# A two-layer graph attention kernel: the output summed in a tile of its own by ScalarE and GpSimd, the first layer norm applied on GpSimd, two VectorE steps reordered

## The chip, the cores and the metric

One core of a Trainium2 chip runs the whole kernel. The metric is the device time of one execution in microseconds (us). The time given for a kernel is the median of several executions; the profile is of one further execution.

## The reference, cut to what matters

For each of 32 graphs of 256 nodes with 512 features there are two pre-normed graph attention layers:

```
h = maximum(layernorm(x), 0)
q, k, v = h @ Wq + bq, h @ Wk + bk, h @ Wv + bv          # 16 heads of 32
attn = softmax(where(adj == 0, -inf, q k^T * scale))     # per head, 256 x 256
x = x + (attn v) @ Wo + bo

h = maximum(layernorm(x), 0)
alpha = maximum((h @ wq1) (h @ wk1)^T, 0) * (adj != 0)
alpha = softmax(alpha, axis=nodes)
x = x + alpha @ (h @ weight)
```

Everything is float32. The kernel makes each large product of three float16 products: every operand is split into a high half (the value rounded to float16) and a low half (the value less the high half), and hi*hi, hi*lo and lo*hi are summed in PSUM.

## The kernel before, in words

**The sweep.** `sweep` calls `body(t, ...)` for t = -1 to 32. One call does graph `t`'s first attention (its 16 heads, one per step), the second layer of graph `p = t - 1`, and the front of graph `n = t + 1` (transposed input, first q/k products, first value half). The table `DENSE` lists which dense products stand in which of the 16 steps, and `ROLE` says for which of the three graphs each is. The order of the work is written out by hand, for each engine a queue of its own; the engines meet in semaphores only. The calls t = 2 to 29 are one hardware loop.

**A step on TensorE** (`body` of the tensor block): `turn(s)` transposes the exponentials of head s through PSUM (L425), `scores(s + 2)` makes q k^T of the head after the next (L410), `weigh(s - 1)` multiplies by the values (L443, L445), and then come the step's dense products (L360) and dense transposes (h1 L478, h2 L484, ot L510).

**The same step elsewhere.** VectorE (`body` at L957) subtracts for the low half of the turned exponentials (`turned_low`, L800), sums two heads' outputs in every second step (`sum_parts`, L811 to L813), masks the scores of head s + 2 (`mask`, L792), and then makes the low halves of the dense products (`dense_low`). ScalarE (L678) copies the turned tile to float16 (`turned_high`, L598), takes the exponentials of head s + 1 (L588), and makes the high halves of the dense products. GpSimd (L1087) divides the heads by their sums (`norm_heads`, L1081), adds the output bias to the residual (L1101), turns the adjacency into masks (L1110, L1119) and works out the first layer norm's reciprocal deviation in 15 small instructions (L1063 to L1071).

**The ring.** Dense results go through three PSUM banks in turn. A product may start when the earlier user of its bank is released; `RELEASE` names the semaphore for each. For `av0` and `av1` (alpha times the values, the last product of a graph) it is `final`, for `v1` it is `lo["v"]`, and `h1_0` follows `v1` in its bank, `h1_1` follows `h2_0`, and `g0` follows `h2_1`.

**The output.** `dense_low` of VectorE computes `x1 = av * undo_final + x1` in place for each half (L930) in steps 13 and 14 and raises `final`. SyncE, at the end of its body, waits for `final` of graph p and stores `x1` (L345); at the top of the next body it issues the two adjacency loads (L328, L332), and then the 16 transfers of head group 1 (`stack_heads`, L318), which wait for the low half of `qk1` from step 15. Four transfers serve one head; heads 4 to 7 are group 1, and `scores(4)` stands in step 2. ScalarE, at the top of its body, waits for `stored` of the graph before (L683), since the load of the next `x1` (L684) overwrites what is stored, and then goes on with `turned_high(0)`. `x1` is `out_bias` richer after GpSimd's L1101 in step 1.

**The first layer norm.** `first_stats` (L826) takes the statistics of the tile `xa` in steps 7 and 9, GpSimd's `reciprocal_deviation` follows in step 9, and VectorE's `normalise(0, ...)` (L859) rewrites `xa` in step 12. TensorE transposes it in step 6 of the next body (L478). The second layer norm is VectorE's alone (L846 to L859, steps 4 and 5).

**The second softmax.** Its low half `e_lo` (L951) is made on VectorE at the start of step 13, from the SBUF tiles `work` and `e_hi`; `av0`'s product in step 13 waits for it. `hw1`'s low half (L913) stands at the end of step 12.

Of the kernel before, what the change touches and what calls it, by code (L numbers as in the profile page):

```python
# [6 lines left out]
P = 128  # L7
# [14 lines left out]
NSTEPS = (3 + 4 * NEWTON_ROUNDS, 2 + 3 * NEWTON_ROUNDS)  # L22
# [48 lines left out]
AL_STEP = step_of("al")  # L71

STATS1, VAR1, NORM1 = (7, 9), 9, 12
VAR2, NORM2 = 4, 5

X1_STEP, KEEP_STEP, FAR_STEP = 1, 3, 10

# [39 lines left out]
def two_layers(nc, x, adj, adj_t, wq, wk, wv, wo, bq, bk, bv, bo, w1, wq1_t, wk1_t, out):  # L117
# [10 lines left out]
    with ctx:  # L128
# [6 lines left out]
        def sem(name):  # L135
# [28 lines left out]
        x1 = sb("x1", [P, QT, DIM], f32)  # L164
        adj_in = sb("adj_in", [P, QT, NODES], i32)
# [33 lines left out]
        rstd = [sb(f"rstd{n}", [P, QT], f32) for n in (1, 2)]  # L199
        newton = [sb(f"newton{n}", [P, 3, QT], f32) for n in (1, 2)]  # L200
# [37 lines left out]
        far_ok = sem("far_ok")  # L238
# [15 lines left out]
                   "av0": (final, 2, 0), "av1": (final, 2, 1),  # L254
# [45 lines left out]
        def _(sp):  # L300
# [22 lines left out]
            def body(t, prev, cur, nxt, later):  # L323
# [19 lines left out]
                if prev:  # L343
                    sp.wait_ge(final, count(p, 2, 1))
                    sp.dma_start(out_v[p, :, :, :], x1[:]).then_inc(stored, 16)  # L345
# [229 lines left out]
        def _(act):  # L575
# [26 lines left out]
            def dense_high(name, b):  # L602
# [48 lines left out]
                elif name.startswith("g"):  # L651
                    act.wait_ge(mm["g"], count(b, 2, k))
                    if started(b - 1):
# [3 lines left out]
                                         ACT.Copy).then_inc(hi["g"], 1)  # L657

# [19 lines left out]
            def body(t, prev, cur, nxt, later):  # L678
                p, n = t - 1, t + 1
                present = {-1: prev, 0: cur, 1: nxt}  # L680
                if prev:
                    if started(p - 1):
                        act.wait_ge(stored, count(p - 1, 16, 15))  # L683
# [30 lines left out]
        def _(dve):  # L714
# [141 lines left out]
            def normalise(which, src, dst, b):  # L856
                dve.wait_ge(nstep[which], count(b, NSTEPS[which], NSTEPS[which] - 1))
                for q in range(QT):
                    nc.vector.tensor_scalar(dst[:, q, :], src[:, q, :], meanvar[which][:, q, 0:1],  # L859
                                            rstd[which][:, q:q + 1], ALU.subtract, ALU.mult  # L860
                                            ).then_inc(normed[which], 1)
# [6 lines left out]
            def dense_low(name, b):  # L868
# [59 lines left out]
                elif name.startswith("av"):  # L928
                    dve.wait_ge(mm["av"], count(b, 2, k))
                    nc.vector.scalar_tensor_tensor(out=x1[:, k, :], in0=src[:],  # L930
                                                   scalar=undo_final[:, 0:1], in1=x1[:, k, :],
                                                   op0=ALU.mult, op1=ALU.add).then_inc(final, 1)
# [24 lines left out]
            def body(t, prev, cur, nxt, later):  # L957
                p, n = t - 1, t + 1
                present = {-1: prev, 0: cur, 1: nxt}
                for s in range(HEADS):  # L960
                    if prev and s == NORM2:
                        normalise(1, x1, work, p)
                    if prev:
                        second_softmax(s, p)
                    if cur:
# [190 lines left out]
```

## Time and profile before

| what | value |
|---|---|
| median of 3 executions | 1924.84 us (1921.4 to 1926.27) |
| the profiled execution, its own time | 1918.12 us |
| its span, first to last instruction | 1916.3 us |
| TensorE matmul busy | 1779.5 us (93%) |
| VectorE busy | 1620.9 us (85%) |
| ScalarE busy | 1087.8 us (57%) |
| GpSimd busy | 452.0 us (24%) |
| mean granted TensorE clock | 0.990 of full speed |

Engines in the rows: PE is TensorE's matmul, PEld its weight load (beside PE), DVE VectorE, ACT ScalarE, POOL GpSimd, SP SyncE; a q behind a name is the engine's instruction queue when it issues a transfer. Tiles carry the program's names without digits, so `x` is `x1` and `h_hi` may be `h1_hi` or `h2_hi`. The matmuls are pipelined: each lasts longer than the distance to the next.

### The profile page before, as it was taken

To read this page: it belongs to the slowest core of one execution; us is meant where nothing else is said; L and a number is where in the kernel's file an instruction comes from. 1 tells how busy PE (TensorE), PEld (TensorE's weight loads), DVE (VectorE), ACT (ScalarE), POOL (GpSimd) and SP (SyncE) were. 2 spreads that over 40 slices of the span, in tenths; PEclk is the share of its full clock that TensorE was granted. 3 is DMA by queue.
4 is the path that set the end of the run, shared out by engine and by line. 5 is a ranking of instruction groups with operands and counts; after the bars stand their busy time and mean duration, and the time that the engine had idled before them with its cause. 6 is when DMAs were issued, how large, how long until landed. Compare 5 with 4: busy or idle time off the path is not lost.

```text
span 1916.3 us, 53466 instructions
## 1 busy us (share of the span) xinstructions
PE 1779.5 (93%) x16817; PEld 1404.2 (73%) x16817; DVE 1620.9 (85%) x4904; ACT 1087.8 (57%) x2381; POOL 452.0 (24%) x1190
## 2 busy tenths in 40 slices
PE   3789999999999999999999999999999999999986
PEld 2557777777777777777777777777777777777763
DVE  5688888988888898888888888888888888888884
ACT  2356555656565555656566565656565656656551
POOL 1022221222122222222122222212221222222111
PEclk9899999999999999999999999999999999999998
DMA  3412122222222222222222221222222222222121
GB/s 109 139 53 77 50 84 81 81 70 78 74 58 80 84 69 78 79 59 74 79 86 67 79 79 51 82 82 71 79 79 68 65 78 85 68 79 79 44 58 39
DMA packets 195401, 142.48 MB, mean 74 GB/s; under 512 B 36000, under 2 KB 167072, under 8 KB 195360
## 3 DMA queue, kind: packets, MB, share of 16 engines
q1 hardware_dynamic: 178224, 108.93, 19.9%
q10 hardware_dynamic: 17136, 33.03, 5.5%
q8 instruction: 22, 0.36, 0.1%
q14 instruction: 19, 0.16, 0.0%
HBM read 57.94 MB, written 16.78 MB: 39 GB/s over the span
## 4 chain that ended last, share of the span: by engine, by line
PE 50%; DVE 28%; issue 8%; DMA 6%; ACT 5%; SPq 1%; ACTq 1%; DVEq 1%; POOL 0%; POOLq 0%
PE ring L360 34%; PE turned L425 6%; DVE probs L792 6%; DMA out_dram<-x 5%; ACT probs L588 3%; PE score L410 3%; DVE probs_t_lo L800 3%; DVE x L930 2%; DVE val L891 2%; PE ring L478 2%; PE pv L443 2%; DVE work L859 2%; DVE o_sum L813 2%; DVE xa L859 2%; DVE e_lo L951 1%
## 5 line engine op out<-in xcount | busy, mean ns | idle before, releaser
L598 ACT ACTIVATE probs_t_hi<-turned 128x512 f16<-128x512 f32 x512 | 304.7, 595 | 371.5 <-PE turned L425 336.9
L588 ACT ACTIVATE probs<-probs,least 128x256 f32<-128x256 f32 x1024 | 461.3, 503 | 10.8 <-DVE least L792 10.8
L792 DVE CUSTOM_DVE_ANT_0 probs<-score,far,undo_score 128x256 f32<-128x256 f32 x1024 | 450.5, 478 | 9.6 <-DVE far L978 9.6
L1081 POOL TENSOR_TENSOR heads_out<-o_sum,o_rcp 128x64 f32<-128x64 f32 x512 | 144.6, 303 | 1150.3 <-DVE o_sum L813 1141.1
L800 DVE TENSOR_TENSOR probs_t_lo<-turned,probs_t_hi 128x512 f16<-128x512 f32 x512 | 350.3, 684 | 50.8 <-ACT probs_t_hi L598 47.3
L425 PE MATMUL turned<-ident,probs 128*128 128x128 f32 x2048 | 311.6, 275 | 42.7 <-ACT probs L588 42.7
L425 PEld LDWEIGHTS turned<-ident,probs 128*128 128x128 f32 x2048 | 244.6, 142 | 89.1 <-ACT probs L588 53.3
L410 PE MATMUL score<-stack 128*128 128x256 f16 x1024 | 197.1, 274 | 16.4 <-DMA stack<-stage 16.4
L443 PE MATMUL pv<-val,probs_t_hi 128*128 128x65 f16 x2048 | 184.7, 191 | 4.6 <-DVE o_sum L813 2.7
L445 PE MATMUL pv<-val,probs_t_lo 128*128 128x33 f16 x2048 | 178.2, 179 | 0.0
L443 PEld LDWEIGHTS pv<-val,probs_t_hi 128*128 128x128 f16 x2048 | 157.8, 97 | 11.7 <-DVE probs_t_lo L800 5.6
L627 ACT ACTIVATE stage<-ring,bias_q 128x256 f16<-128x256 f32 x128 | 60.7, 475 | 160.0 <-PE ring L360 84.5
L360 PE MATMUL ring<-h_hi,wm_hi 128*128 128x256 f16 x512 | 140.0, 274 | 3.3 <-DVE h_lo L864 3.2
L360 PE MATMUL ring<-h_lo,wq_hi 128*128 128x256 f16 x512 | 141.3, 276 | 0.0
L360 PE MATMUL ring<-h_hi,wq_lo 128*128 128x256 f16 x512 | 141.3, 276 | 0.0
L360 PE MATMUL ring<-h_hi,wq_hi 128*128 128x256 f16 x512 | 141.2, 276 | 0.0
L360 PE MATMUL ring<-h_hi,wk_lo 128*128 128x256 f16 x512 | 140.8, 275 | 0.0
L360 PE MATMUL ring<-h_lo,wk_hi 128*128 128x256 f16 x512 | 140.8, 275 | 0.0
L360 PE MATMUL ring<-h_hi,wk_hi 128*128 128x256 f16 x512 | 140.6, 275 | 0.0
L445 PEld LDWEIGHTS pv<-val,probs_t_lo 128*128 128x128 f16 x2048 | 136.2, 96 | 6.0
L360 PE MATMUL ring<-h_lo,wm_hi 128*128 128x256 f16 x512 | 140.1, 274 | 0.0
L360 PE MATMUL ring<-h_hi,wm_lo 128*128 128x256 f16 x512 | 140.1, 274 | 0.0
(160 smaller groups left out, 4307.8 us busy)
## 6 DMA issues: line engine op xcount, KB each, us to landing
stack<-stage SPq DMA_DIRECT2D x2048, 32.0 KB, 1.9
x<-x_dram ACTq DMA_DIRECT2D x32, 512.0 KB, 4.4
out_dram<-x SPq DMA_DIRECT2D x32, 512.0 KB, 2.9
xa<-x_dram ACTq DMA_DIRECT2D x31, 512.0 KB, 3.7
adj_in<-adj_dram SPq DMA_DIRECT2D x32, 256.0 KB, 2.9
adjt_in<-adj_t_dram SPq DMA_DIRECT2D x32, 256.0 KB, 3.0
wq_raw<-wq_dram SPq DMA_DIRECT2D x2, 512.0 KB, 6.2
wk_raw<-wk_dram SPq DMA_DIRECT2D x2, 512.0 KB, 7.9
```

The lines of the kernel that those rows point to most:

```text
L360: last = nc.tensor.matmul(dst, a, b, start=(k == 0 and s == 0), stop=(k == tiles - 1 and s == 2))
L410: last = nc.tensor.matmul(score[u % 2][:, q * NODES:(q + 1) * NODES], stack[:, g % 2, i, 0, q * P:(q + 1) * P], stack[:, g % 2, i, 1, :], ...
L425: last = nc.tensor.transpose(turned[u % 2][:, at:at + P], probs[:, u % 2, q, k * P:(k + 1) * P], ident[:])
L443: nc.tensor.matmul(pv4[:, slot, 0:VCOLS], pH[:, u % 2, k, cols], val[:, k, u, 0:VCOLS], start=(k == 0), stop=False)
L445: last = nc.tensor.matmul(pv4[:, slot, HEAD:VCOLS], pL[:, u % 2, k, cols], val[:, k, u, HEAD:VCOLS], start=False, stop=(k == QT - 1))
L588: last = nc.scalar.activation(probs[:, u % 2, q, :], probs[:, u % 2, q, :], ACT.Exp, bias=least[:, u % 2, q:q + 1], scale=-1.0)
L598: nc.scalar.activation(pH[:, u % 2, :, :], turned[u % 2][:].rearrange("p (k n) -> p k n", k=QT), ACT.Copy).then_inc(hi["p"], 1)
L627: nc.scalar.activation(stage[:, k % 2, 0, :], src[:, 0:NODES], ACT.Identity, bias=bias_q[:, k:k + 1])
L792: last = nc.vector.tensor_tensor_reduce(out=probs[:, u % 2, q, :], in0=score[u % 2][:, q * NODES:(q + 1) * NODES], in1=far[:, q, :], scale ...
L800: nc.vector.tensor_tensor(pL[:, u % 2, :, :], turned[u % 2][:].rearrange("p (k n) -> p k n", k=QT), pH[:, u % 2, :, :], ALU.subtract).then ...
L859: nc.vector.tensor_scalar(dst[:, q, :], src[:, q, :], meanvar[which][:, q, 0:1], rstd[which][:, q:q + 1], ALU.subtract, ALU.mult).then_inc ...
L1081: last = nc.gpsimd.tensor_tensor(dst, o_sum[:, pair % 2, q:q + 3:2, :], o_rcp[:, pair % 2, q:q + 3:2].unsqueeze(2).broadcast_to([P, 2, HEAD]),
```

## The change

The output is no longer summed in `x1` by VectorE. ScalarE scales the product into a new tile `xo` (semaphore `weighed`, which also releases the ring bank), GpSimd adds `x1` to it in steps 14 and 15 (`residual`, semaphore `final`), and SyncE stores `xo`. ScalarE's load of the next `x1` waits for `final` instead of `stored`; the wait for `stored` moves to ScalarE's first write to `xo`, in step 13 of the next body. The first layer norm is applied by GpSimd, in step 12 (`first_normalise`, with one more small instruction for the negated mean). The statistics move from steps 7 and 9 to steps 8 and 9. On VectorE, `sum_parts` of step 0 stands ahead of `turned_low(0)`, and the low half of `v1` stands in step 5 right behind `turned_low(5)`, ahead of `mask(7)`.

```diff
-NSTEPS = (3 + 4 * NEWTON_ROUNDS, 2 + 3 * NEWTON_ROUNDS)
+NSTEPS = (4 + 4 * NEWTON_ROUNDS, 2 + 3 * NEWTON_ROUNDS)
-STATS1, VAR1, NORM1 = (7, 9), 9, 12
+FULL_STEP = step_of("v1")
+STATS1, VAR1, NORM1 = (8, 9), 9, 12
+FINAL = (14, 15)
+        xo = sb("xo", [P, QT, DIM], f32)
-                   "av0": (final, 2, 0), "av1": (final, 2, 1),
+                   "av0": (weighed, 2, 0), "av1": (weighed, 2, 1),
 # SyncE
-                    sp.dma_start(out_v[p, :, :, :], x1[:]).then_inc(stored, 16)
+                    sp.dma_start(out_v[p, :, :, :], xo[:]).then_inc(stored, 16)
 # ScalarE, dense_high
+                elif name.startswith("av"):
+                    act.wait_ge(mm["av"], count(b, 2, k))
+                    if k == 0 and started(b - 1):
+                        act.wait_ge(stored, count(b - 1, 16, 15))
+                    nc.scalar.activation(xo[:, k, :], src[:], ACT.Copy, scale=undo_final[:, 0:1]
+                                         ).then_inc(weighed, 1)
 # ScalarE, body
-                        act.wait_ge(stored, count(p - 1, 16, 15))
+                        act.wait_ge(final, count(p - 1, 2, 1))
                     act.dma_start(x1[:], x_v[p, :, :, :]).then_inc(x1_in, 16)
 # VectorE, dense_low
-                elif name.startswith("av"):
-                    dve.wait_ge(mm["av"], count(b, 2, k))
-                    nc.vector.scalar_tensor_tensor(out=x1[:, k, :], in0=src[:],
-                                                   scalar=undo_final[:, 0:1], in1=x1[:, k, :],
-                                                   op0=ALU.mult, op1=ALU.add).then_inc(final, 1)
 # VectorE, body
                     if prev:
                         second_softmax(s, p)
+                    if s == 0 and prev:
+                        sum_parts(HEADS // 2 - 1, p)
                     if cur:
                         turned_low(s, t)
-                    if s == 0 and prev:
-                        sum_parts(HEADS // 2 - 1, p)
-                    elif s > 0 and s % 2 == 0 and cur:
+                    if s == FULL_STEP and cur:
+                        dense_low("v1", t)
+                    if s > 0 and s % 2 == 0 and cur:
                         sum_parts(s // 2 - 1, t)
...
-                    if s == NORM1 and cur and later:
-                        normalise(0, xa, xa, n + 1)
                     for name in DENSE[s]:
+                        if name == "v1" and cur:
+                            continue
...
-                if later and not cur:
-                    normalise(0, xa, xa, n + 1)
...
-            normalise(0, xa, xa, 0)
 # GpSimd
+                step(nc.gpsimd.tensor_scalar(minus_mean[:], meanvar[0][:, :, 0], -1.0, None,
+                                             ALU.mult))
...
+            def first_normalise(b):
+                pool.wait_ge(nstep[0], count(b, NSTEPS[0], NSTEPS[0] - 1))
+                settle(pool, pool_settled)
+                for q in range(QT):
+                    nc.gpsimd.tensor_scalar(xa[:, q, :], xa[:, q, :], minus_mean[:, q:q + 1],
+                                            rstd[0][:, q:q + 1], ALU.add, ALU.mult
+                                            ).then_inc(normed[0], 1)
+
+            def residual(k, b):
+                pool.wait_ge(weighed, count(b, 2, k))
+                nc.gpsimd.tensor_tensor(xo[:, k, :], xo[:, k, :], x1[:, k, :], ALU.add
+                                        ).then_inc(final, 1)
...
                         norm_heads(s // 2 - 1, t)
+                    if s == NORM1 and later:
+                        first_normalise(n + 1)
+                    for k in range(QT):
+                        if s == FINAL[k] and prev:
+                            residual(k, p)
...
             reciprocal_deviation(0)
+            first_normalise(0)
             sweep(pool, body)
```

## Rows read from the trace of the kernel before

**Rows 1.** Busy time by engine in one whole period; us, PE, PEld, DVE, ACT, POOL, clock

```profile
902.22:958.66 56.44, 54.44 (x526) 43.36 (x525) 49.36 (x152) 33.55 (x74) 14.11 (x37) 1.00 0.26 74
```

**Rows 2.** Who waited for whom, whole run: us in total, times, longest us

```profile
PE turned L425 <- ACT probs L588: 42.7, 36, 1.6
```

**Rows 3.** Timeline of ScalarE around the top of a body; start us, us

```profile
918.35 0.47 ACT L629 ACTIVATE stage<-ring,bias_k 128x256 f16<-128x256 f32 x1
919.34 0.39 ACTq L684 DMA_DIRECT2D x<-x_dram  x1
919.92 0.60 ACT L598 ACTIVATE probs_t_hi<-turned 128x512 f16<-128x512 f32 x1 [1.11 <-DMA out_dram<-x]
920.41 0.89 ACT L588 ACTIVATE probs<-probs,least 128x256 f32<-128x256 f32 x2
```

**Rows 4.** Timeline of TensorE: the turns of steps 1 and 2

```profile
921.36 0.66 PE L425 MATMUL turned<-ident,probs 128*128 128x128 f32 x4 [1.24 <-ACT probs L588]
924.28 0.60 PE L425 MATMUL turned<-ident,probs 128*128 128x128 f32 x4
```

**Rows 5.** Timeline of SyncE's queue over the same stretch

```profile
916.25 0.40 SPq L345 DMA_DIRECT2D out_dram<-x  x1
...
917.93 0.37 SPq L332 DMA_DIRECT2D adjt_in<-adj_t_dram  x1
919.75 6.41 SPq L318 DMA_DIRECT2D stack<-stage  x10
```

**Rows 6.** Tile stack, 921.4 to 922.0: transfers three and four of group 1

```profile
DMA to landing us min/median/max: 2.7/2.8/2.8
```

**Rows 7.** Page, transfers by line: KB each, median us from issue to landing

```profile
stack<-stage SPq DMA_DIRECT2D x2048, 32.0 KB, 1.9
```

**Rows 8.** Timeline of VectorE in steps 12 to 14

```profile
907.79 1.06 DVE L859 TENSOR_SCALAR xa<-xa,meanvar,rstd 128x512 f32<-128x512 f32 x2
908.77 0.68 DVE L913 TENSOR_TENSOR hw_lo<-ring,hw_hi 128x512 f16<-128x512 f32 x1
909.38 0.86 DVE L951 SCALAR_TENSOR_TENSOR e_lo<-work,l_rcp,e_hi 128x256 f16<-128x256 f32 x2
...
915.32 0.74 DVE L930 SCALAR_TENSOR_TENSOR x<-ring,undo_final,x 128x512 f32<-128x512 f32 x1
```

**Rows 9.** Timeline of ScalarE and TensorE's weight loads: what e_lo and av0 wait for

```profile
908.08 0.60 ACT L650 ACTIVATE hw_hi<-ring 128x512 f16<-128x512 f32 x1 [0.53 <-PE ring L360]
...
910.31 0.10 PEld L360 LDWEIGHTS ring<-hw_hi,e_hi 128*128 128x128 f16 x1 [0.36 <-issue]
```

**Rows 10.** Timeline of GpSimd in steps 12 to 14

```profile
907.82 0.72 POOL L1081 TENSOR_TENSOR heads_out<-o_sum,o_rcp 128x64 f32<-128x64 f32 x2
914.07 0.54 POOL L1081 TENSOR_TENSOR heads_out<-o_sum,o_rcp 128x64 f32<-128x64 f32 x2 [5.53 <-DVE o_sum L813]
```

**Rows 11.** Groups of instructions by line and shape: busy us, mean ns of one

```profile
L1101 POOL TENSOR_TENSOR x<-x,out_bias 128x512 f32<-128x512 f32 x64 | 79.9, 1270 | 43.5 <-DMA x<-x_dram 43.5
...
L1110 POOL TENSOR_SCALAR keep<-adjt_in 128x256 bf16<-128x256 int32 x64 | 67.3, 1069 | 0.0
...
L859 DVE TENSOR_SCALAR work<-x,meanvar,rstd 128x512 f32<-128x512 f32 x64 | 31.8, 539 | 0.0
...
L1071 POOL TENSOR_TENSOR rstd<-rstd,newton 128x2 f32<-128x2 f32 x96 | 18.7, 195 | 17.6 <-POOL newton L1070 17.6
```

**Rows 12.** Timeline of VectorE and TensorE in steps 5 and 6

```profile
940.07 0.69 DVE L891 TENSOR_TENSOR val<-ring,val 128x512 f16<-128x512 f32 x1
940.67 1.28 DVE L864 SCALAR_TENSOR_TENSOR h_lo<-ring,h_hi 128x512 f16<-128x512 f32 x2
...
940.90 1.24 PE L478 MATMUL ring<-ident,xa 128*128 128x128 f32 x8 [0.51 <-DVE val L891]
942.10 0.27 PE L360 MATMUL ring<-h_hi,wm_hi 128*128 128x256 f16 x1
```

**Rows 13.** The chain that ended last, in order of time, in the first 100 us

```profile
18.57 1.00 DVE xa L859 x2
```

More of the change, by code:

```diff
@@ L199, in two_layers @@
         rstd = [sb(f"rstd{n}", [P, QT], f32) for n in (1, 2)]
+        minus_mean = sb("minus_mean", [P, QT], f32)
         newton = [sb(f"newton{n}", [P, 3, QT], f32) for n in (1, 2)]
@@ L237, in two_layers @@
         normed = [sem("normed1"), sem("normed2")]
-        far_ok = sem("far_ok")
+        far_ok, weighed = sem("far_ok"), sem("weighed")
         head_ok = sem("head_ok")
@@ L854, in reciprocal_deviation, with second_normalise @@
                                                         op0=ALU.add, op1=ALU.mult))
-            def normalise(which, src, dst, b):
-                dve.wait_ge(nstep[which], count(b, NSTEPS[which], NSTEPS[which] - 1))
+            def second_normalise(b):
+                dve.wait_ge(nstep[1], count(b, NSTEPS[1], NSTEPS[1] - 1))
                 for q in range(QT):
-                    nc.vector.tensor_scalar(dst[:, q, :], src[:, q, :], meanvar[which][:, q, 0:1],
-                                            rstd[which][:, q:q + 1], ALU.subtract, ALU.mult
-                                            ).then_inc(normed[which], 1)
+                    nc.vector.tensor_scalar(work[:, q, :], x1[:, q, :], meanvar[1][:, q, 0:1],
+                                            rstd[1][:, q:q + 1], ALU.subtract, ALU.mult
+                                            ).then_inc(normed[1], 1)
             def relu_low(dst, src, high, done):
@@ L961, in body @@
                     if prev and s == NORM2:
-                        normalise(1, x1, work, p)
+                        second_normalise(p)
                     if prev:
                         second_softmax(s, p)
+                    if s == 0 and prev:
+                        sum_parts(HEADS // 2 - 1, p)
                     if cur:
                         turned_low(s, t)
-                    if s == 0 and prev:
-                        sum_parts(HEADS // 2 - 1, p)
-                    elif s > 0 and s % 2 == 0 and cur:
+                    if s == FULL_STEP and cur:
+                        dense_low("v1", t)
+                    if s > 0 and s % 2 == 0 and cur:
                         sum_parts(s // 2 - 1, t)
```

## The prediction

> **What bounds the kernel now.** I read the windows of one period first. A graph takes 56.44 us, and TensorE is busy for 54.44 of them at full clock, so its work is a floor and about 2.0 us per graph can be won without taking work from it [rows 1]. VectorE's 49.36 is not the bound as a whole, so taking work from it counts only where TensorE waits for it. The list of waits, then the timelines, show three places.
>
> (a) **Step 1.** `turn(1)` waits 1.24 us for ScalarE's exponentials [rows 4], and waits of this kind sum to 42.7 us [rows 2]. ScalarE finished with `qk1` at about 918.8 but sat at the top of the body until the store landed; it issued the `x1` load at 919.34, turned at 919.92 and took the exponentials at 920.41 [rows 3]. The store left at 916.25 [rows 5], so this wait is a store's latency on TensorE's path, in the 30 bodies t = 2 to 31.
>
> (b) **Step 6.** `h1_0` waits 0.51 us for the low half of `v1`, which frees its bank [rows 12].
>
> (c) **Step 13.** The weight load of `av0` comes 0.36 us after the one before, right after `e_lo` ends at 910.24 [rows 8, 9].
>
> **The change, part by part.**
>
> *ScalarE's wait.* `final` will come from GpSimd. Its `norm_heads` of step 14 ends at 914.61 [rows 10]; two additions of 128x512, at 1.27 each by the same form in L1101 [rows 11], end at 917.15, against 916.06 for VectorE's last sum [rows 8]. That is before ScalarE reaches the wait (its last `qk1` copy starts at 918.35 and lasts 0.47 [rows 3]), so the wait costs nothing. The load can be issued beside that copy, at about 918.5, and from issue to `turn(1)` the trace shows 921.36 - 919.34 = 2.02 us [rows 3, 4]: `turn(1)` at 920.5. TensorE is free at 921.36 - 1.24 = 920.12. Some 0.4 us of the 1.24 stays, 0.85 goes.
>
> *What is late next.* `scores(4)` stands in step 2, about 0.4 us (estimated from the turn's 0.60) after its turn at 924.28 [rows 4], so at 924.7. It needs four transfers of group 1. They leave SyncE from 919.75 at 6.41 / 10 = 0.64 each, the fourth at 921.67, and it lands 2.75 later, at 924.4 [rows 5, 6]. So only 0.3 us can be taken out of steps 1 and 2 before this landing becomes the wait, unless the landing comes earlier. Unhindered such a transfer lands in 1.9 [rows 7], at 923.6, which would allow 1.1. What hinders it is the `x1` load, issued at 919.34 beside it. In the changed kernel that load leaves 0.8 us sooner, which clears the way for the fourth transfer; but the store leaves about 1.1 later (917.3), and both adjacency loads with it. SyncE takes 917.93 - 916.25 = 1.68 from the store to the second of them and some 0.6 more to be free [rows 5], so at 919.6: just before the low half of `qk1` releases it at 919.75. The traffic is the same, in a narrower stretch. Ends: landing 0.8 earlier (all 0.85 of the step kept), or 0.9 later (a loss of 0.6). I take a landing 0.4 earlier, since the load that hinders it today is the part that moves forward: 0.7 us per graph won.
>
> *VectorE's two sums and the first norm taken away.* 0.74 x 2 and about 1.0 of work per graph [rows 8]. The sums stand where VectorE waits for TensorE or ScalarE afterwards, so nothing follows. The norm (907.79 to 908.77) stands ahead of `hw_lo` and `e_lo`, but `hw_lo` needs ScalarE's `hw_hi`, ready at 908.68 [rows 9]: `e_lo` gains 0.05 us, no more.
>
> *ScalarE's two copies,* 0.60 each (the same shape as its turned copy [rows 3]), come when it is idle; the first may push `turned_high(14)` by under 0.1, hidden by the exponentials that are ready long before their turn. Cover gone, they would cost 1.2. The wait for the older `stored` is 50 us stale there.
>
> *GpSimd's norm.* It follows `norm_heads` of step 12, which in the changed kernel ends near 908.7 (908.54 now, some 0.4 later for the one small instruction more, less the 0.18 that it lost beside VectorE's norm) [rows 10]. No row shows a float32 tensor_scalar of 128x512 on GpSimd. Per element L1110 takes (1069 - 195) / 254 = 3.4 ns, which makes 1.96 us; the 128x64 products take 0.27 each, (270 - 195) / 62 = 1.2 ns, which makes 0.8 [rows 10, 11]. I take 1.27, L1101's shape and type. Two of them end at 911.3, at most 912.6, before the next `norm_heads` at 914.07, and `h1` needs them half a graph later. Beside them VectorE runs `e_lo`, which reads two SBUF tiles. The nearest case is the norm of today beside `norm_heads`: 1.06 for the pair instead of 0.99 on VectorE, 0.72 instead of 0.54 on GpSimd [rows 8, 10, 11]. For `e_lo` I charge 0.1 us.
>
> The Trainium skill (SBUF — State Buffer, two separate sides) speaks against this step: a VectorE instruction with two SBUF inputs and a GpSimd instruction that reads SBUF exclude each other for a whole instruction. The trace's pair agrees in kind, though its GpSimd instructions are short. By the rule the sum would be that of the first rival below (1931 to 1960, priced there from rows), by the pair's row it is 1905.
>
> *The two moves.* `v1`'s low half moves ahead of `mask(7)`, from 940.07 to 939.27 (its high half is long ready), so (b) goes. But `g0` at 942.10 waits for the bank that `h2_1`'s low half frees at 941.95 [rows 12], and VectorE's work up to there is the same, so TensorE gets there at the same time: zero. `sum_parts` ahead of `turned_low(0)` delays that by 0.5 where ScalarE's turned copy comes 0.9 sooner: zero. The statistics moved to step 8 end in the same step 9: zero.
>
> *Ends.* Ahead of the sweep VectorE's norm stood on the chain with 1.00 us [rows 13]: -1. After the last product a copy (0.60) and an addition (1.27) stand for a sum of 0.74, behind an addition for the first half: +1.
>
> **Sum.** 0.70 + 0.05 - 0.10 = 0.65 us in 30 bodies is 19.5. From the profiled execution's 1918.1 (span 1916.3): 1898.6. The median of the runs shown is 6.7 above that execution; on its footing 1905.
>
> **The rivals.**
>
> *GpSimd's norm holds up `e_lo` (slower).* Place: step 13, `av0`'s wait for `e_lo`. The first GpSimd instruction runs from 908.73 to 908.73 + T, VectorE wants `e_lo` at 909.34. If they take turns, `e_lo` ends at 908.73 + T + 0.4 + T + 0.47: with T = 1.27, 912.14, 1.9 later than now; net -0.75 + 1.9 = 1.15 lost per graph, +35, 1960. With T = 0.8 it is 0.95 later, net +0.2, 1931. It decides from a delay of 0.75 us on. For it: the rows of the pair above. Against it: they show 0.07 on VectorE, and both `e_lo` instructions may slip in behind the first GpSimd one (0.6 later, 1920).
>
> *The landing eats it (no change).* Store, adjacency and `x1` together keep the fourth transfer where it is: 0.3 less 0.05, about 8 us; if it lands 0.3 later, nothing: 1917 to 1925. For it: 0.3 us is all the room that today's landing leaves.
>
> *All three stalls go (much faster).* 1.24 + 0.5 + 0.3 = 2.0 x 30 = 60, 1865. Against it: `g0`'s wait and ScalarE's path in step 1.
>
> *The change doesn't do what it says:* `final` from GpSimd later than 918.8, so that ScalarE still waits; the additions would have to take 2.1 each instead of 1.27. Unlikely.
>
> **Chances.** Forecast 0.47; norm against `e_lo` 0.34 (0.26 of it slower, 0.05 same, 0.03 faster); landing 0.15 (0.10 same, 0.04 slower, 0.01 faster); all stalls 0.02; not as it says 0.02 (same). A measurement of this kernel tells some 0.3% (6 us) from no change. Faster 0.52, same 0.18, slower 0.30. As both signs hold weight: the forecast's own range is 1893 to 1915 (landing from 0.8 earlier to unchanged); the whole range reaches to 1945, into the first rival with T up to about 1.0, and leaves out its longer T and the case of all stalls gone.
>
> **What would show it.** Right: ScalarE's `x1` load at once behind its `qk1` copy, `turn(1)` waiting 0.3 to 0.5, `scores(4)` then waiting some 0.1 to 0.6 for a transfer, `e_lo` at 0.86 for the pair, `h1_0` without a wait and `g0` with one instead, a period of 55.8. Wrong: `e_lo` beyond 1.2 for the pair and `av0` waiting for it over 0.5; SyncE's group 1 starting more than 0.2 us behind VectorE's low half of `qk1`; a period at or over 56.4.

## The result and the profile after: slower by 1.1%

The changed kernel takes 1945.2 us (median of 4, 1939.26 to 1949.56) where the kernel before takes 1923.14 (median of 4): the ratio is 1.0108, with a 95% interval from 1.0093 to 1.0123. A gain of 20 us was forecast and a loss of 22 came. The profiled execution took 1943.4 us, its span is 1941.6, its mean granted TensorE clock 0.985 (before: 0.990). From 200 to 1850 us the clock is 1.00 in both, to two digits; the difference lies mostly in the first and last graphs.

| us | before | after |
|---|---|---|
| TensorE matmul busy | 1779.5 | 1784.4 |
| VectorE busy | 1620.9 | 1552.7 |
| ScalarE busy | 1087.8 | 1127.7 |
| GpSimd busy | 452.0 | 593.1 |
| store to store, one graph (median) | 56.45 | 57.17 |

Work left VectorE as announced, and it didn't help. The period is read from the distance between successive stores on SyncE: before it is 56.4 to 56.6 in nearly every graph, after it wanders from 56.35 to 59.3. A period that varies points to something that isn't an engine's own work. The list of waits of the changed kernel says what (waiting engine, line and releaser: us in total, times, longest):

```profile
PE score L414 <- DMA stack<-stage: 57.7, 32, 12.3
...
PE turned L429 <- ACT probs L592: 22.0, 34, 2.3
PE ring L482 <- DVE h_lo L874: 18.4, 30, 0.6
```

`turn(1)`'s waits for ScalarE fell from 42.7 to 22.0, as forecast [rows 2]. But the scores now wait for a transfer of `stack` in every graph; before, this wait was 16.4 us in 3 places, 12.3 of it in one of them near the start (at 65 us). The new wait costs more than the old one gave back. SyncE's timeline of one graph:

```profile
924.85 0.40 SPq L349 DMA_DIRECT2D out_dram<-xo  x1
925.90 0.39 SPq L332 DMA_DIRECT2D adj_in<-adj_dram  x1
926.54 0.37 SPq L336 DMA_DIRECT2D adjt_in<-adj_t_dram  x1
927.12 8.97 SPq L322 DMA_DIRECT2D stack<-stage  x14
```

And ScalarE's beside it:

```profile
925.72 0.47 ACT L633 ACTIVATE stage<-ring,bias_k 128x256 f16<-128x256 f32 x1
925.93 0.47 ACTq L694 DMA_DIRECT2D x<-x_dram  x1
926.59 0.60 ACT L602 ACTIVATE probs_t_hi<-turned 128x512 f16<-128x512 f32 x1 [0.40 <-PE pv L449]
927.08 0.90 ACT L592 ACTIVATE probs<-probs,least 128x256 f32<-128x256 f32 x2
```

The store (512 KB), two adjacency loads (256 KB each) and the `x1` load (512 KB) are all issued between 924.85 and 926.54, and the first 32 KB transfer of head group 1 follows 0.58 us behind the last of them. Before, that distance was 1.82 (917.93 to 919.75) and the store was 3.5 ahead of it [rows 5]. In the chain of waits, two successive graphs:

```profile
927.12 0.62 SPq L322
927.79 0.60 SPq L322
928.43 0.60 SPq L322
929.07 2.93 DMA stack<-stage
932.05 0.39 PE score L414 x2
...
985.47 4.06 DMA stack<-stage
989.57 0.39 PE score L414 x2
```

The fourth transfer of the group takes 2.93 us in one graph and 4.06 in the next; the matmul starts when it is there. Over the 30 graphs t = 2 to 31 it takes 2.4 to 4.6 with a median of 3.70; before it took 1.9 to 3.1 with a median of 2.73, of which [rows 6] show one graph. What this costs is the way from `turn(2)` to `scores(4)`. Before, behind the turn at 924.28 [rows 4], and then in the first of the two graphs above:

```profile
924.72 0.38 PE L410 MATMUL score<-stack 128*128 128x256 f16 x2
```

```profile
930.75 0.60 PE L429 MATMUL turned<-ident,probs 128*128 128x128 f32 x4
932.05 0.39 PE L414 MATMUL score<-stack 128*128 128x256 f16 x2 [0.70 <-DMA stack<-stage]
```

It is 0.44 us before and 1.30 in this graph; the median of the 30 graphs is 2.08. The page's list of DMA issues shows the crowd from the other side (KB each, median us from issue to landing; before: 4.4, 2.9, 2.9 and 3.0):

```profile
x<-x_dram ACTq DMA_DIRECT2D x32, 512.0 KB, 5.1
out_dram<-xo SPq DMA_DIRECT2D x32, 512.0 KB, 3.4
...
adj_in<-adj_dram SPq DMA_DIRECT2D x32, 256.0 KB, 4.1
adjt_in<-adj_t_dram SPq DMA_DIRECT2D x32, 256.0 KB, 5.5
```

What makes the store late is GpSimd's second addition, from its timeline:

```profile
921.67 0.54 POOL L1099 TENSOR_TENSOR heads_out<-o_sum,o_rcp 128x64 f32<-128x64 f32 x2 [3.58 <-DVE o_sum L823]
922.17 2.50 POOL L1088 TENSOR_TENSOR xo<-xo,x 128x512 f32<-128x512 f32 x2
```

It ends at 924.67, 0.48 before TensorE's first turn of the new body (925.15). VectorE's last sum ended at 916.06, 1.7 before that point (917.77) [rows 8].

### The profile page after: what moved, and what is told of

It is laid out like the page before. It is cut to its first block, busy times and chain, and to the rows that moved or that the text cites. A ratio compares the mean times of both kernels' runs of the same rounds, so it can differ in the third digit from the quotient of the medians.

```text
span 1941.6 us, 53657 instructions
## 1 busy us (share of the span) xinstructions
PE 1784.4 (92%) x16817; PEld 1401.5 (72%) x16817; DVE 1552.7 (80%) x4776; ACT 1127.7 (58%) x2445; POOL 593.1 (31%) x1350
## 4 chain that ended last, share of the span: by engine, by line
PE 66%; DVE 17%; DMA 7%; issue 4%; SPq 4%; ACT 1%; DVEq 1%; POOL 0%; ACTq 0%; POOLq 0%
PE ring L364 48%; PE turned L429 7%; DMA stack<-stage 6%; PE score L414 4%; SPq L322 3%; DVE probs L802 3%; PE pv L447 3%; DVE work L869 1%; DVE stage L895 1%; DVE x L916 1%; PE pv L449 1%; DVE probs_t_lo L810 1%; DVE val L901 1%; DVE h_lo L874 1%; PE ring L482 1%
## 5 line engine op out<-in xcount | busy, mean ns | idle before, releaser
L592 ACT ACTIVATE probs<-probs,least 128x256 f32<-128x256 f32 x1024 | 461.4, 503 | 14.7 <-DVE least L802 11.2
L1099 POOL TENSOR_TENSOR heads_out<-o_sum,o_rcp 128x64 f32<-128x64 f32 x512 | 139.3, 293 | 970.4 <-DVE o_sum L823 961.1
L414 PE MATMUL score<-stack 128*128 128x256 f16 x1024 | 197.2, 275 | 57.7 <-DMA stack<-stage 57.7
L414 PEld LDWEIGHTS score<-stack 128*128 128x128 f16 x1024 | 97.9, 98 | 70.9 <-DMA stack<-stage 65.3
```

The lines of the kernel that those rows point to most:

```text
L414: last = nc.tensor.matmul(score[u % 2][:, q * NODES:(q + 1) * NODES], stack[:, g % 2, i, 0, q * P:(q + 1) * P], stack[:, g % 2, i, 1, :], ...
L592: last = nc.scalar.activation(probs[:, u % 2, q, :], probs[:, u % 2, q, :], ACT.Exp, bias=least[:, u % 2, q:q + 1], scale=-1.0)
L1099: last = nc.gpsimd.tensor_tensor(dst, o_sum[:, pair % 2, q:q + 3:2, :], o_rcp[:, pair % 2, q:q + 3:2].unsqueeze(2).broadcast_to([P, 2, HEAD]),
```

## The experiments

The theory after the result: `final` comes later, so the large transfers run into head group 1, and the fourth of its transfers sets the time. The rivals: the `x1` load, which the change issues earlier, is the one that disturbs; GpSimd's norm beside VectorE costs time; the new split of the work over the engines costs time by itself.

**1. The `x1` load later.**

```diff
 # ScalarE, body: from its top to behind exponentials(1) of step 0
-                if prev:
-                    if started(p - 1): act.wait_ge(final, ...)
-                    act.dma_start(x1[:], ...)
+                    if prev and s == 0:
+                        if started(p - 1): act.wait_ge(final, ...)
+                        act.dma_start(x1[:], ...)
```

> The changed kernel with one thing moved: ScalarE waits for final and issues the x1 load behind the exponentials of step 0 instead of at the top of the body, so the load leaves about 1.3 us later (0.5 later than in the kernel before, relative to the last product of qk1). Theory (the store, both adjacency loads and the x1 load now run at the same time as the first transfers of group 1, and TensorE waits for the fourth of these in step 2): the load leaves the heap, the first four transfers land earlier, the waits of scores(4) fall from 57.7 us to about 35, the time from 1945 to about 1920 to 1932. Rival (what hinders the transfers is the store and the adjacency loads ahead of them on SyncE's queue, which leave 1 us later than before, and the x1 load adds nothing): no change, within 5 us of 1945. Second rival (the x1 load matters by when it ends, so later is worse): slower than 1950.

1937.71 us (1933.44 to 1939.76), ratio to the kernel before 1.0058 (1.004 to 1.0076). The waits:

```profile
PE score L414 <- DMA stack<-stage: 64.8, 32, 12.6
...
PE turned L429 <- ACT probs L592: 7.3, 6, 2.3
```

The wait for ScalarE in step 1 is gone (14.7 us less), and half of it came back one step later as more wait for the same transfer (7.1 us more). The time is 7 us shorter, so neither the theory's range nor the first rival's was met. The load also moved less than expected, 0.3 us and not 1.3: its median place is 1.10 behind the body's first turn instead of 0.78, since ScalarE's queue issues it while the engine is still at its turned copy:

```profile
927.52 0.60 ACT L602 ACTIVATE probs_t_hi<-turned 128x512 f16<-128x512 f32 x1
927.69 0.38 ACTq L701 DMA_DIRECT2D x<-x_dram  x1
928.00 0.91 ACT L592 ACTIVATE probs<-probs,least 128x256 f32<-128x256 f32 x2
```

That is still ahead of group 1, which starts at 1.98. So this run doesn't take the load out of the way, and can't say what it costs; runs 4 and 10 can.

**2. Both adjacency loads behind group 1.**

```diff
 # SyncE, body: ahead of the adjacency loads
+                if cur:
+                    stack_heads(1, t)
```

> The changed kernel with SyncE issuing the 16 transfers of head group 1 ahead of the two adjacency loads. Theory (contention of all four large transfers with group 1): only the store and the x1 load are left beside the first transfers; group 1 still starts when qk1's low half is there; the fourth lands about 1 us sooner, scores(4) waits less than 0.3 us per graph, and the period falls by about 0.9 us: about 1912 to 1920. Rival (the x1 load alone is what hinders them): scores(4) keeps about half of its wait, 1930 to 1940.

1897.89 us (1893.99 to 1902.29), ratio 0.9866 (0.985 to 0.9883): 47 us under the changed kernel, and 14 under the range expected. The waits:

```profile
PE turned L430 <- ACT probs L593: 18.5, 34, 1.5
...
PE ring L489 <- DVE work L870: 16.9, 31, 6.9
PE score L415 <- DMA stack<-stage: 14.3, 3, 10.1
```

The scores wait in 3 places again. The fourth transfer lands in 1.90 (median), 1.8 sooner where 1 had been expected, and the `x1` load, 5.1 in the changed kernel, in 3.8. The store and the `x1` load leave where they left in the changed kernel. There is a new small wait for VectorE's second norm (`work`); run 9 is about that.

**3. The store behind group 1 too.**

```diff
 # SyncE, body
+                if cur: stack_heads(1, t)
+                if prev and started(p - 1):
+                    sp.wait_ge(final, ...); sp.dma_start(out_v[p - 1, ...], xo[:])
                 if nxt: ...adjacency loads
```

> The changed kernel with the store of the output and the two adjacency loads all issued behind the 16 transfers of head group 1. Theory: only the x1 load is left beside them; the first transfer lands near 2.3 us, the fourth near 2.0, scores(4) waits for nothing, turn(1) keeps its wait of 0.53 us, a period of about 55.5: 1900 to 1910. Rival (x1 load alone): the same as the run with the adjacency loads behind, no better than 1930.

1898.1 us (1896.07 to 1901.28), ratio 0.9865, just under the range expected. The store's place gives nothing beyond run 2: what group 1 must be ahead of is the pair of adjacency loads.

**4. The output's own tile alone.** The kernel before, with VectorE's sums kept but written to `xo`, and the `x1` load waiting for `final`.

```diff
-                        act.wait_ge(stored, count(p - 1, 16, 15))
+                        act.wait_ge(final, count(p - 1, 2, 1))
...
-                    nc.vector.scalar_tensor_tensor(out=x1[:, k, :], ...
+                    if k == 0 and started(b - 1): dve.wait_ge(stored, ...)
+                    nc.vector.scalar_tensor_tensor(out=xo[:, k, :], ...
```

> The kernel before with the output in its own tile and nothing else: VectorE sums into xo, SyncE stores xo, ScalarE's x1 load waits for final. The store leaves at its old time, 1.05 us sooner than in the changed kernel, and the x1 load at its new, early time. Theory (all four at once is what hurts, and GpSimd's sum is what moved the store and the adjacency loads into the heap): some overlap is left, landing of the fourth between both kernels, 1905 to 1925. Rival (the early x1 load alone is to blame): as slow as the changed kernel, 1940 to 1950. Rival (GpSimd's and ScalarE's extra work is to blame in another way): 1895 to 1905.

1913.42 us (1910.0 to 1913.87), ratio 0.9934 (0.9917 to 0.995). With `final` as early as before, the freed wait does gain, though more than half of it is eaten: `turn(1)` comes 0.78 us sooner behind the body's first turn, and `scores(4)`, which now waits for its transfer, 0.55 later behind `turn(2)` (medians).

```profile
PE score L411 <- DMA stack<-stage: 27.6, 27, 12.6
...
PE turned L426 <- ACT probs L589: 18.1, 34, 1.1
```

The fourth transfer takes 2.76 (median), against 2.73 in the kernel before. The only transfer that leaves at another time than there is the `x1` load, 0.8 us sooner, and it makes no difference to that landing.

**5. `final` one addition earlier, all else as changed.**

```diff
-FINAL = (14, 15)
+FINAL = (13, 14)
```

> The changed kernel with GpSimd's two additions one step earlier each, in steps 13 and 14, so that the first is done ahead of step 14's head division and final comes one addition (1.27 us) sooner: the store and the adjacency loads leave at their old time, the x1 load stays early. Theory (the 1 us by which GpSimd's sum moves SyncE's queue into group 1 is the step that failed): about as fast as the run with the output tile alone, 1908 to 1920. Rival (the early x1 load is what hurts): within 6 us of 1945. Rival (something else that GpSimd or ScalarE does): between, 1925 to 1940.

1910.71 us (1909.37 to 1915.29), ratio 0.9945 (0.9928 to 0.9962). One constant is worth 34 us. It moves the store and both adjacency loads by the same 1.2 us. SyncE's timeline of one graph:

```profile
912.93 0.40 SPq L349 DMA_DIRECT2D out_dram<-xo  x1
...
916.43 47.24 SPq L322 DMA_DIRECT2D stack<-stage  x64
```

The store is 3.5 ahead of the group, as it was before the change. The adjacency loads land in 3.0 and 3.2 instead of 4.1 and 5.5, the fourth transfer in 2.73 (median), and the scores' wait is 34.5 us instead of 57.7.

**6. The norm back on VectorE.**

```diff
+                    if s == NORM1 and cur and later:      # VectorE
+                        dve_first_normalise(n + 1)
...
-                    if s == NORM1 and later:              # GpSimd
-                        first_normalise(n + 1)
```

> The changed kernel with the first layer norm back on VectorE in step 12. Theory (the norm is off TensorE's path on either engine): within 5 us of 1945. Rival (the norm on GpSimd holds up e_lo, in the trace of the changed kernel 0.92 us for the pair instead of 0.86): 3 us faster at most. Rival of the prediction (GpSimd's norm is the cause of the loss): 1915 or faster.

1945.14 us (1942.71 to 1948.68), ratio 1.0118: the time of the changed kernel. Where GpSimd applies the norm costs nothing and gains nothing here. The two timelines of the changed kernel beside each other:

```profile
916.18 1.92 POOL L1082 TENSOR_SCALAR xa<-xa,minus_mean,rstd 128x512 f32<-128x512 f32 x2
```

```profile
916.09 0.69 DVE L923 TENSOR_TENSOR hw_lo<-ring,hw_hi 128x512 f16<-128x512 f32 x1 [0.83 <-ACT hw_hi L654]
916.70 0.92 DVE L956 SCALAR_TENSOR_TENSOR e_lo<-work,l_rcp,e_hi 128x256 f16<-128x256 f32 x2
```

Both `e_lo` lie wholly beside GpSimd's norm and take 0.92 for the pair instead of 0.86. GpSimd loses more: where nothing of that kind runs beside it (the first norm, at 12.28 us) its two instructions take 0.77 each, here the first takes 0.77 and the second, which has `e_lo` beside it, 1.17. Nobody waits for it.

**7. Both edits, 1 and 2.**

```diff
+                if cur: stack_heads(1, t)                 # SyncE, first
...
+                    if prev and s == 0: ...x1 load        # ScalarE, behind exponentials(1)
```

> Both moves at once on the changed kernel: the adjacency loads behind group 1, and the x1 load behind the exponentials of step 0. With the adjacency loads gone from the stretch, the fourth transfer has room, and turn(1) loses its last wait of 0.46 us per graph in 30 graphs: 14 us below the run with the adjacency loads alone, 1884 to 1890. Rival (the late x1 load then collides with group 1 and scores(4) waits, as it did with the adjacency loads in front): 1895 to 1905.

1899.09 us (1895.63 to 1900.14), ratio 0.988 (0.9861 to 0.9899). The expected further gain didn't come. As in run 1, the load left only 0.3 us later. `turn(1)` waits no more, but:

```profile
912.75 0.39 PE L415 MATMUL score<-stack 128*128 128x256 f16 x2 [0.17 <-DMA stack<-stage]
```

The fourth transfer is issued 3.92 behind the first turn of the body; with the 1.9 that it takes in this run and in run 2 it lands at 5.8. Some 0.2 us of the 0.46 that `turn(1)` waited in run 2 was all that could be had, and the runs can't tell even that from nothing.

**8. The kernel before with the adjacency loads behind group 1.**

```diff
 # SyncE, body of the kernel before: ahead of the adjacency loads
+                if cur:
+                    stack_heads(1, t)
```

> The kernel before with only the adjacency loads behind group 1. Theory (there ScalarE's wait for the store sets turn(1), and the fourth transfer lands just in time anyway): no change, 1920 to 1925. Then the change of output tile and engines is worth about 25 us once the transfers are out of the way. Rival (group 1 limited the kernel before as well): 1905 to 1915.

1927.65 us (1926.58 to 1931.96), ratio 1.0033 (1.002 to 1.0045). That is slower by 0.3%, clear of the noise and just above the range expected. The fourth transfer lands in 1.92 (median) instead of 2.73, so the adjacency loads held it up in the kernel before too, but nothing gains by it, since ScalarE's wait for the store sets the time first (`turn(1)`'s waits stay at 40.9 us). So the 47 us of run 2 are no general merit of that order: they are the harm undone plus the gain that the change had made room for. What makes it slower is the cost of the late adjacency load that run 9 deals with:

```profile
PE ring L485 <- DVE work L860: 19.3, 30, 4.9
```

The way from VectorE's second sum of `wo1` to `work` is 6.81 us (median) here and 6.34 before, and `turn(1)` comes 0.13 sooner; together they make the 0.33 by which a graph is longer. This order with `keep` moved was not run on the kernel before; by these two numbers it would gain about 4 us (0.13 in 30 graphs, an estimate).

**9. Run 2's order, with `keep` made three steps later.** In run 2 the adjacency lands later, and GpSimd makes the mask `keep` beside the second layer norm's Newton steps on VectorE. GpSimd's and VectorE's timelines of run 2:

```profile
920.20 2.13 POOL L1134 TENSOR_SCALAR keep<-adjt_in 128x256 bf16<-128x256 int32 x2 [7.01 <-DMA adjt_in<-adj_t_dram]
```

```profile
920.26 0.36 DVE L858 TENSOR_SCALAR rstd<-newton 128x2 int32<-128x2 int32 x1
```

This tiny instruction takes 0.17 without company (run 9); in the 32 graphs of run 2 its median is 0.28.

```diff
-X1_STEP, KEEP_STEP, FAR_STEP = 1, 3, 10
+X1_STEP, KEEP_STEP, FAR_STEP = 1, 6, 10
```

> The changed kernel with the adjacency loads behind group 1 and GpSimd's keep mask made in step 6 instead of step 3. With the late adjacency load the keep mask ran beside VectorE's small two-input instructions of the second layer norm, some of which took 0.36 and 0.24 us instead of 0.17 and 0.16, and the normalised tile came 0.27 us later after wo1's sum. Theory (GpSimd's instruction beside them holds them up, and this chain sets g0): 0.27 us less in 30 graphs, 8 us: 1887 to 1893. Rival (something else delays them, or the chain does not set g0): 1895 to 1901.

1892.56 us (1890.74 to 1894.66), ratio 0.9847 (0.9831 to 0.9864). That is 5 us by the medians, and the intervals of the two ratios overlap; the traces are clearer, a graph takes 55.48 instead of 55.73. The norm's wait is gone:

```profile
PE ring L489 <- DVE work L870: 5.0, 1, 5.0
```

**10. Own tile alone, with the adjacency loads behind.** Run 4's edit and run 8's together; nothing moves between engines and VectorE's order is the old one.

```diff
+                if cur: stack_heads(1, t)                 # SyncE, first
...
+                    nc.vector.scalar_tensor_tensor(out=xo[:, k, :], ...
```

> The kernel before with the output in its own tile (VectorE sums into it, the x1 load waits for final) and the adjacency loads behind group 1; no work moved to ScalarE or GpSimd. Theory (the gain is the store's latency taken off ScalarE's queue and nothing else; who sums and who applies the norm is off the path): the same as the changed kernel with the adjacency loads behind, 1894 to 1902. Rival (VectorE's relief is worth something once the transfers are out of the way): 1905 to 1912.

1908.96 us (1907.28 to 1909.42), ratio 0.9934: 11 us above run 2, where the theory had none.

**11. Run 2 with VectorE's three moves undone.**

```diff
-STATS1, VAR1, NORM1 = (8, 9), 9, 12
+STATS1, VAR1, NORM1 = (7, 9), 9, 12
...
-                    if s == 0 and prev: sum_parts(HEADS // 2 - 1, p)
                     if cur: turned_low(s, t)
-                    if s == FULL_STEP and cur: dense_low("v1", t)
+                    if s == 0 and prev: sum_parts(HEADS // 2 - 1, p)
```

> The changed kernel with the adjacency loads behind group 1 and the three moves in VectorE's order undone (v1's low half behind mask(7), sum_parts of step 0 behind turned_low, statistics in steps 7 and 9). Theory (v1's move turns TensorE's wait ahead of h1_0 into one of the same end ahead of h1_1 and g0, the others are hidden): the same as with the moves, 1894 to 1902. Rival (the moves are worth the 0.5 us per graph that the wait of h1_0 shows): 1908 to 1915.

1909.25 us (1906.47 to 1911.63), ratio 0.9938 (0.992 to 0.9956): the time of run 10. So the 11 us between runs 10 and 2 (13 by the ratios to the kernel before, which was run beside each) are the moves, which I had put at nothing, and not the change of engines. Both runs landed in the ranges of their rivals, but for another reason than either rival names. TensorE's timelines show where. This run:

```profile
914.34 0.66 PE L430 MATMUL turned<-ident,probs 128*128 128x128 f32 x4 [0.46 <-ACT probs L593]
...
915.48 0.63 PE L515 MATMUL ring<-ident,heads_out 128*128 128x128 f32 x4
...
917.26 0.60 PE L430 MATMUL turned<-ident,probs 128*128 128x128 f32 x4
```

Run 2, with the moves:

```profile
906.74 0.66 PE L430 MATMUL turned<-ident,probs 128*128 128x128 f32 x4 [0.46 <-ACT probs L593]
...
907.67 0.64 PE L515 MATMUL ring<-ident,heads_out 128*128 128x128 f32 x4
...
909.45 0.60 PE L430 MATMUL turned<-ident,probs 128*128 128x128 f32 x4
```

From `turn(1)` to the transposition of the heads' outputs (L515) there are 1.14 us in the one and 0.93 in the other, and from `turn(1)` to `turn(2)` 2.92 and 2.71. The outputs of heads 14 and 15 come from GpSimd's product, which waits for `sum_parts` on VectorE. GpSimd's timeline, this run first and run 2 after it:

```profile
914.79 0.54 POOL L1096 TENSOR_TENSOR heads_out<-o_sum,o_rcp 128x64 f32<-128x64 f32 x2 [3.75 <-DVE o_sum L824]
```

```profile
906.45 0.54 POOL L1100 TENSOR_TENSOR heads_out<-o_sum,o_rcp 128x64 f32<-128x64 f32 x2 [3.01 <-DVE o_sum L824]
```

Here the product starts 0.45 behind `turn(1)`, in run 2 it starts 0.29 ahead of it. By these timelines the move of `sum_parts` is worth 0.21 us per graph, about 6 of the 11 us; it was not undone by itself. The list of waits doesn't name it, since TensorE's own idle time there is short. It is in the kernel before too: 1.15 from 921.36 to the transposition at 922.51. The median graph shows no more than this (55.95 against 55.73). In the two profiled executions, 14.6 us apart, the first store is 3.8 later and the last distance between stores 2.6 longer with the moves undone, and the mean granted clock there is 0.986 instead of 0.991, all of the difference outside 200 to 1850 us. Whether the moves cause that is open.

**12. All of it together.** Group 1 ahead of the adjacency loads, `keep` in step 6, `final` one addition earlier, the `x1` load behind the exponentials.

```diff
-X1_STEP, KEEP_STEP, FAR_STEP = 1, 3, 10
-FINAL = (14, 15)
+X1_STEP, KEEP_STEP, FAR_STEP = 1, 6, 10
+FINAL = (13, 14)
+                if cur: stack_heads(1, t)                 # SyncE, first
+                    if prev and s == 0: ...x1 load        # ScalarE, behind exponentials(1)
```

> All of it on the changed kernel: adjacency loads behind group 1, keep mask in step 6, final one addition sooner, x1 load behind the exponentials of step 0. The fourth transfer of group 1 leaves 3.92 us after qk1's last product and can't land in less than 1.9, so scores(4) can come 0.19 us sooner at most than with turn(1)'s wait of 0.46: 2 to 6 us below the run with the keep mask moved alone, 1883 to 1890. Rival (the x1 load, now beside the first transfers, costs what turn(1) saves): the same as that run within 2 us, or slower.

1887.0 us (1885.53 to 1889.5), ratio 0.9824 (0.9807 to 0.984), period 55.38. This is under both kernels, by 1.8% under the one before and by 3.0% under the changed one (1887.0 / 1945.2 = 0.970). What is left of the waits in this version:

```profile
PE score L415 <- DMA stack<-stage: 19.4, 18, 12.4
PE ring L483 <- DVE h_lo L875: 18.4, 30, 0.6
PE turned L430 <- ACT probs L593: 6.3, 6, 2.0
```

## Why the prediction was wrong, step by step

**ScalarE's wait: right.** The additions took 2.50 for the pair (forecast 2.54), ScalarE never waited for `final`, its load left beside the `qk1` copy, and `turn(1)` waits 0.53 (forecast 0.4, from 1.24).

**SyncE's start of group 1: right.** It starts 1.98 us behind the first turn of the body in both kernels. The loads didn't hold the issue up; they held up the data.

**The landing: the step that failed.** I wrote of the fourth transfer that "what hinders it is the `x1` load", that this load leaves sooner while the store and both adjacency loads leave about 1.1 later, and took "a landing 0.4 earlier". It came 0.97 later: 3.70 from issue instead of 2.73, issued at the same 3.92 behind the body's first turn. That is beyond my upper end of 0.9 in the median, and in the worst graph of each 1.5 later (4.57 against 3.06). I had two opposite pushes on one transfer and named the wrong load as the one at work. The runs separate them (us; places against the first turn of the body, "behind" is after the 16 transfers of group 1, the last column from issue to landing; medians of 30 graphs; group 1 starts at 1.98 in all):

| kernel | store | adjacency loads | `x1` load | fourth transfer |
|---|---|---|---|---|
| before | -1.53 | -0.47, 0.16 | 1.57 | 2.73 |
| run 4 | -1.53 | -0.48, 0.16 | 0.79 | 2.76 |
| run 5 | -1.53 | -0.47, 0.16 | 0.78 | 2.73 |
| after | -0.29 | 0.76, 1.39 | 0.78 | 3.70 |
| run 1 | -0.30 | 0.75, 1.39 | 1.10 | 3.37 |
| run 8 | -1.53 | behind | 1.45 | 1.92 |
| run 10 | -1.53 | behind | 0.79 | 1.91 |
| run 2 | -0.30 | behind | 0.79 | 1.90 |
| run 3 | behind | behind | 0.79 | 1.90 |

The `x1` load 0.8 sooner changes nothing (before and run 4). The adjacency loads behind group 1 bring the landing to 1.9 wherever the store and the `x1` load stand. So they were already the hindrance in the kernel before, and what the change did was to bring them 1.2 us nearer. Only beside them there does the `x1` load show: 0.3 later takes 0.33 off (run 1). In the kernel before both have landed (at 2.44 and 3.15) when the fourth transfer is issued; what is late too are the three ahead of it, which take 3.4, 3.0 and 2.6 there and 3.0, 2.6 and 2.3 in run 8. Why two loads of 256 KB on SyncE's own queue do this, while 512 KB on ScalarE's queue, still under way when the fourth transfer is issued (0.79 + 3.81 = 4.60 in run 2), don't, stays open: no run changes their bytes, their rows or their queue.

This term makes the miss. `scores(4)` waits for the landing in every graph, so the landing alone sets the time: from the body's first turn to `scores(4)` it is 7.67 instead of 6.96, and a graph is 0.72 longer. Forecast was 0.65 less: 1.37 of difference, 41 us in 30 graphs, and the measured time is 40 above the forecast (1945.2 - 1905).

**The rivals.** "The landing eats it" was the mechanism that came true (with the adjacency loads and not the `x1` load as its cause), but I had capped it at no change (1917 to 1925, chance 0.15, 0.04 of it slower). No row bounded it from above: none showed such a transfer with these loads so close ahead of it. My own sum did have the case: "0.9 later (a loss of 0.6)" is 18 us in 30 graphs, about 1943 on the median's footing, near what was measured; I priced it and then left it out of the rival and of the chances. "GpSimd's norm holds up `e_lo`", to which I gave 0.34 and most of the slower side (0.26 of 0.30), is refuted by run 6 and by the rows beside it. GpSimd's norm takes 0.77 and 1.17 (forecast 1.27 each, ends 0.8 and 1.96), and VectorE lost 0.06 on the pair (I charged 0.1). The row that I took for the nearest case was of another kind: its VectorE instruction reads one tile, `e_lo` reads two. The Trainium skill (SBUF — State Buffer, two separate sides) would have the one engine blocked for a whole instruction of the other. This trace doesn't show it for VectorE: the first `e_lo` starts 0.52 behind GpSimd's first instruction, which runs for 0.77, and takes 0.52 instead of 0.47. The 0.40 is lost by GpSimd, where nothing waits. That the 1945.2 us lie so near the upper end of my range (1945) is luck: only that refuted rival stretched it so far.

**`sum_parts` ahead of `turned_low(0)`: forecast zero, measured 0.21 us per graph.** I asked who waits for `turned_low(0)`, and not who waits for `o_sum`: GpSimd's product and TensorE's transposition behind it (run 11). In the changed kernel itself this gain is lost in the wait for the fourth transfer.

**`v1`'s low half: zero, right.** `h1_0` waits no more and `h1_1` waits 0.6 instead (18.4 us in 30 places, above) for `h2_0`'s low half, where I had expected the wait at `g0`. From VectorE's second sum of `wo1` to `g0` there are 10.68 us before and after, and 10.94 in run 2 with the move as in run 11 without it (medians).

**Ends.** Forecast -1 and +1. The first store is at 182.5 instead of 179.9 and the last two gaps between stores sum to 2.9 us more. As the first store stands between 178.0 and 183.6 in the profiles of runs 2, 9 and 11, whose way there is nearly the same, I can't say more of it than some 3 us.

**The account per graph,** in us, medians of the 30 graphs, from one body's first turn to the next (before: 56.46). `turn(1)` is taken from the first turn, `sum_parts` is the way from `turn(1)` to `turn(2)`, `scores(4)` that from `turn(2)` to it, `keep` that from the second sum of `wo1` to `work` (6.34 before):

| kernel | `turn(1)` | `sum_parts` | `scores(4)` | `keep` beside Newton | sum | measured |
|---|---|---|---|---|---|---|
| after | -0.71 | -0.20 | +1.64 | 0 | 57.19 | 57.18 |
| run 2 | -0.78 | -0.20 | 0 | +0.26 | 55.74 | 55.73 |
| run 4 | -0.78 | 0 | +0.55 | 0 | 56.23 | 56.28 |
| run 5 | -0.80 | -0.20 | +0.75 | 0 | 56.21 | 56.23 |
| run 8 | -0.13 | 0 | 0 | +0.47 | 56.80 | 56.79 |
| run 9 | -0.78 | -0.20 | 0 | 0 | 55.48 | 55.48 |
| run 11 | -0.78 | 0 | 0 | +0.26 | 55.94 | 55.95 |

## What to carry to other kernels

When a wait is removed or an event is moved by a microsecond, write down every transfer that starts within a few microseconds of the next latency-critical one, with its bytes and its queue, before and after. Don't name one of them as the hindrance because it is the nearest: move each by itself first, and look in the trace whether it moved as far as intended. Here the bulk loads just ahead on the same queue were it; issued behind the small critical transfers they cost nothing there, and then the question is who runs beside the consumers of the later load. And for each step moved on an engine, follow every value that it makes to its last reader, not only the one that stands next to it.

## What the runs showed of the hardware that I had not expected

- The latency of a 32 KB transfer between SBUF tiles depends on bulk loads ahead of it. The fourth of group 1 took 1.9 us with no adjacency load ahead, though a store and a load of 512 KB each left 4.2 and 3.1 us ahead of it (run 2); 2.7 with the adjacency loads (256 KB each) 4.4 and 3.8 ahead of it (before, runs 4 and 5); and 3.7 with them 3.2 and 2.5 ahead (after), and then it varies from graph to graph, 2.4 to 4.6. The large ones suffer too: the second adjacency load took 3.0 and took 5.5.
- The `x1` load on ScalarE's queue, issued behind the exponentials in the program (run 1), left while the engine was still at the copy ahead of them, 0.3 us ahead of the first of the exponentials.
- A GpSimd float32 tensor_scalar of 128x512 took 0.77 us, less than a tensor_tensor of that shape (1.27), although an int32 to bfloat16 tensor_scalar of half the size takes 1.07 [rows 11].
- Of two engines that use SBUF at once, which one loses differs: VectorE's 128x2 instruction went from 0.17 to 0.36 beside GpSimd's `keep`, whose pair took 2.13 as it does alone (1.07 each); the 128x256 pair `e_lo` went only from 0.86 to 0.92 beside GpSimd's norm, whose second instruction went from 0.77 to 1.17.
